# Merged key and value projections, an earlier sign mask, and gathers that stream up to 128 value columns

**Profiler page.** One profiled execution on the slowest core, in us unless ns is written; L12 is line 12 of the kernel. 1 busy time (PEld: TensorE's weight loads), 2 busy tenths in 40 slices (PEclk: granted clock), 3 DMA queues, 4 the chain that ended last, 5 costly groups with the idle time before them and its releaser, 6 DMA issues.

```text
span 643.9 us, 7056 instructions
## 1 busy us (share of the span) xinstructions
PE 574.4 (89%) x2500; PEld 368.8 (57%) x2500; DVE 397.1 (62%) x715; ACT 212.4 (33%) x365; POOL 188.8 (29%) x177
## 2 busy tenths in 40 slices
PE   0689899599989989999999999996985997999997
PEld 0334357345535745678778865863322754668886
DVE  7978995999686476245364276536798656564220
ACT  0332100376575456512345055600323611212120
POOL 1100000432134230602924027327370654611000
PEclk9999999797997779999999999997988898999999
DMA  8500100000000000000200000000000000000000
GB/s 326 201 0 0 74 1 1 1 17 16 2 17 13 5 2 2 0 2 1 85 1 0 2 1 1 0 1 0 1 1 0 1 2 0 2 0 1 34 0 33
DMA packets 7106, 13.57 MB, mean 21 GB/s; under 512 B 2032, under 2 KB 5152, under 8 KB 6432
## 3 DMA queue, kind: packets, MB, share of 16 engines
q1 hardware_dynamic: 4480, 7.83, 3.6%
q10 hardware_dynamic: 2592, 5.30, 2.2%
HBM read 11.03 MB, written 1.05 MB: 19 GB/s over the span
## 4 chain that ended last, share of the span: by engine, by line
PE 70%; DVE 17%; ACT 5%; issue 5%; POOL 2%; DMA 1%; DVEq 0%; SPq 0%; POOLq 0%; ACTq 0%
PE bank L1554 20%; PE bank L1643 18%; PE bank L1510 5%; PE bank L1760 5%; PE bank L1568 4%; PE bank L1701 2%; PE bank L1589 2%; PE bank L1719 2%; DVE U L1113 2%; DVE XH L1153 2%; PE bank L1499 2%; DVE U L1120 2%; DVE U L1440 1%; ACT U L930 1%; PE bank L1660 1%
## 5 line engine op out<-in xcount | busy, mean ns | idle before, releaser
L780 POOL TENSOR_TENSOR U<-HT,U 128x512 f32<-128x512 f32 x54 | 59.5, 1124 | 76.3 <-DVE HT L1460 35.1
L794 POOL TENSOR_TENSOR RSTD<-VEPS,NHALF 128x4 f32<-128x4 f32 x12 | 14.0, 1166 | 189.2 <-DVE VEPS L1142 189.2
L1760 PE MATMUL bank<-U 128*128 128x512 f32 x96 | 50.5, 635 | 12.8 <-DVE bank L1373 4.9
L1643 PE MATMUL bank<-WDN,HT 128*128 128x256 f32 x256 | 56.6, 379 | 0.0
L1554 PE MATMUL bank<-XTH,WUGH 128*128 128x512 f32 x128 | 55.5, 434 | 0.0
L1305 DVE SCALAR_TENSOR_TENSOR HT<-bank,WSUG,SG 128x512 f32<-128x512 f32 x32 | 23.9, 750 | 48.4 <-PE bank L1554 39.7
L1643 PEld LDWEIGHTS bank<-WDN,HT 128*128 128x128 f32 x256 | 48.5, 190 | 7.9 <-issue 1.4
L1373 DVE TENSOR_TENSOR bank<-bank,U 128x512 f32<-128x512 f32 x54 | 37.6, 698 | 24.4 <-PE bank L1760 20.8
L1554 PE MATMUL bank<-XTL,WUGH 128*128 128x512 f32 x128 | 50.4, 394 | 0.0
L1554 PE MATMUL bank<-XTH,WUGL 128*128 128x512 f32 x128 | 50.3, 393 | 0.0
L1554 PE MATMUL bank<-XT,WGHOST 128*128 128x512 f32 (+1 forms) x96 | 43.0, 596 | 4.7 <-DVE WGHOST L1125 2.1
(11 more groups left out here) (210 smaller groups left out, 1127.5 us busy)
## 6 DMA issues: line engine op xcount, KB each, us to landing
U<-in_w_ug ACTq DMA_DIRECT2D x2, 1024.0 KB, 11.2
U<-in_w_in SPq DMA_DIRECT2D x1, 1344.0 KB, 5.7
U<-in_gu_idx SPq DMA_DIRECT2D x1, 1120.0 KB, 14.5
X<-in_x SPq DMA_DIRECT2D x2, 512.0 KB, 14.3
WDN<-in_w_dn ACTq DMA_DIRECT2D x2, 512.0 KB, 13.8
U<-in_w_qkv SPq DMA_DIRECT2D x1, 1024.0 KB, 4.6
U<-HT SPq DMA_DIRECT2D x16, 64.0 KB, 2.0
CST<-in_cst ACTq DMA_DIRECT2D x1, 892.0 KB, 12.0
```

The lines of the kernel that those rows point to most:

```text
L780: nc.gpsimd.tensor_tensor(W[n % WBUFS].rearrange("p (h c) -> p h c", c=HP), xd, ft.unsqueeze(2).to_broadcast([P, NH, HP]), ALU.mult).then_ ...
L1643: ins = nc.tensor.matmul(dst[:, i * D:(i + 1) * D], lhs(2 * j + i), rhs, start=(m == 0 and i == 0), stop=(m == last and i == 1), skip_grou ...
L1760: done(nc.tensor.matmul(dst[:, :], GM4[:, t, lv, :], W[n % WBUFS] if lv else XDT[b][:, t, :], start=(t == 0 and lv == LEVELS - 1), stop=Tr ...
```

**Timings so far.**

| what | value |
|---|---|
| median of 3 runs | 642.48 us |
| the profiled execution's own time | 645.73 us |
| its span in the profile | 643.9 us |
| TensorE products busy | 574.4 us, 89% of the span, 2500 instructions |
| TensorE weight loads busy | 368.8 us, 57% |
| VectorE busy | 397.1 us, 62% |
| ScalarE busy | 212.4 us, 33% |
| GpSimd busy | 188.8 us, 29% |
| mean granted TensorE clock | 0.947 of full speed |

**Task.**

```python
q = jnp.einsum('bsd,hd->bhs', x, Wq)
keys = jnp.einsum('bsd,hd->bhs', x, Wk)
v = jnp.einsum('bsd,ed->bse', x, Wv).reshape(B, S, H, dv).transpose(0, 2, 1, 3)
k_idx = jnp.argsort(keys, axis=-1)
...
top_keys = k_sorted[:, :, -k:]
bot_keys = k_sorted[:, :, :k]
...
attn_top = jax.nn.softmax(q[..., None] * top_keys[:, :, None, :], axis=-1)
attn_bot = jax.nn.softmax(q[..., None] * bot_keys[:, :, None, :], axis=-1)
...
out = q_pos * out_top + (1.0 - q_pos) * out_bot
out = out.transpose(0, 2, 1, 3).reshape(B, S, H * dv)
return jnp.einsum('bsd,ed->bse', out, Wo)
```

**Change tried.** The weights of keys and of each value channel are no longer doubled: one projection holds all 128 heads, and ScalarE copies each half of it into both rows of its set, in four copies instead of two per projection. A sequence has five projections (k, v0, v1, q0, q1) instead of eight; the number of copies is the same. A new semaphore lets VectorE begin on the first set's keys after two of the four copies. "clear" is placed ahead of the first residual sum and no longer waits for the first normalization. In "gather" each product streams the columns of its own group and of up to three following ones; the columns of the following groups are overwritten by those groups' own products. The steps between the sets' scores have another order.

```diff
-    out += tail(0, m0=4) + [("resid", 0), ("stats", 2)] + tail(1, 1, 0, 4) + tail(1, m0=4) + [("xhat", 2), ("front", 2)]
-    out += [("resid", 1), ("stats", 3)] + proj(0, "k0") + [("xhat", 3), ("clear",)] + keys(0, 0, 1, 2, 3) + [("front", 3)]
-    out += proj(0, "v00", "v01") + [("turn", 0)] + proj(0, "k1", "q0") + [("perm", 0), ("cast", 0, 0), ("hots", 0)]
-    out += proj(0, "v10", "v11") + [("lay", 0), ("cast", 0, 1)] + proj(0, "q1") + [("qt", 0)] + proj(1, "k0")
-    out += keys(1, 0, 1) + [("qm", 0)] + keys(1, 2, 3)
+    out += tail(0, m0=4) + [("clear",), ("resid", 0), ("stats", 2)] + tail(1, 1, 0, 4) + tail(1, m0=4) + [("xhat", 2), ("front", 2)]
+    out += [("resid", 1), ("stats", 3)] + proj(0, "k") + [("xhat", 3)] + keys(0, 0, 1, 2, 3) + proj(0, "v0", "v1") + [("front", 3)]
+    out += [("turn", 0)] + proj(0, "q0", "q1") + [("qt", 0), ("perm", 0)] + proj(1, "k") + [("cast", 0, 0), ("hots", 0)] + proj(1, "v0")
+    out += [("lay", 0), ("cast", 0, 1)] + keys(1, 0, 1) + [("qm", 0)] + keys(1, 2, 3)

     steps = {
-        (0, 0): [("gather", 0, 0), ("gather", 0, 1), ("turn", 1), ("cast", 1, 0), ("hots", 1), ("lay", 1)] + proj(1, "v00", "v01")
-                + [("cast", 1, 1), ("values", 0)],
-        (0, 1): [("perm", 1)] + proj(1, "k1") + keys(2, 0, 1),
+        (0, 0): proj(1, "v1") + [("gather", 0, 0), ("gather", 0, 1), ("turn", 1), ("cast", 1, 0), ("hots", 1), ("lay", 1)]
+                + proj(1, "q0") + [("cast", 1, 1), ("values", 0)],
+        (0, 1): [("perm", 1)] + proj(1, "q1") + [("qt", 1)] + keys(2, 0, 1) + [("qm", 1)],
         (0, 2): [("gather", 1, 0)] + keys(2, 2, 3) + [("turn", 2), ("hots", 2)],
-        (0, 3): [("gather", 1, 1), ("cast", 2, 0), ("lay", 2)] + proj(1, "v10") + [("values", 1), ("cast", 2, 1)],
-        (1, 0): proj(1, "v11") + [("perm", 2)] + keys(3, 0, 1),
-        (1, 1): proj(1, "q0") + keys(3, 2, 3) + [("combine", 0), ("turn", 3), ("hots", 3)],
-        (1, 2): [("gather", 2, 0)],
-        (1, 3): [("gather", 2, 1), ("lay", 3), ("cast", 3, 0)] + proj(1, "q1") + [("qt", 1), ("values", 2), ("qm", 1), ("cast", 3, 1)],
-        (2, 0): [("gather", 3, 0), ("gather", 3, 1), ("values", 3), ("perm", 3)],
+        (0, 3): [("gather", 1, 1), ("cast", 2, 0), ("lay", 2), ("values", 1), ("cast", 2, 1)],
+        (1, 0): [("perm", 2)] + keys(3, 0, 1),
+        (1, 1): [("gather", 2, 0), ("gather", 2, 1), ("turn", 3)] + keys(3, 2, 3) + [("hots", 3), ("cast", 3, 0), ("lay", 3), ("values", 2)],
+        (1, 2): [("cast", 3, 1), ("combine", 0)],
+        (1, 3): [("gather", 3, 0)],
+        (2, 0): [("gather", 3, 1), ("values", 3), ("perm", 3)],
         (2, 1): [("combine", 1), ("gsplit", 0), ("gsplit", 1)],
         (2, 2): [("gsplit", 2), ("gsplit", 3)],
-        (2, 3): [("oT", 0)] + end(2) + [("stats", 4), ("xhat", 4)],
-        (3, 0): [("gsplit", 4), ("gsplit", 5)],
-        (3, 1): [("front", 4), ("combine", 2)],
+        (2, 3): [("oT", 0), ("gsplit", 4), ("gsplit", 5)],
+        (3, 0): end(2) + [("stats", 4), ("xhat", 4)],
+        (3, 1): [("combine", 2)],
+        (3, 2): [("front", 4)],
     }
...
-PROJ = ("k0", "v00", "v01", "k1", "v10", "v11", "q0", "q1")
+PROJ = ("k", "v0", "v1", "q0", "q1")
...
                 copied(pool, "foldug", 7)
-                pool.wait_ge(xhat_ready, T * (NORMS.index(2) + 1))
                 nc.gpsimd.memset(OHB, 0.0).then_inc(oh_zero, 1)
...
-                link(nc.scalar.activation(dst[lo, ::-1], src[lo, :], ACT.Copy))
-                nc.scalar.activation(dst[hi, :], src[hi, :], ACT.Copy, scale=scale).then_inc(emptied(name, b), 1)
+                lo, hi = slice(0, 64), slice(64, P)
+                for s, heads in enumerate((lo, hi)):
+                    dst, scale = (KEYS[b][s], -1.0) if name == "k" else (V[b][s][int(name[1])], 1.0)
+                    link(nc.scalar.activation(dst[lo, ::-1], src[heads, :], ACT.Copy))
+                    ins = nc.scalar.activation(dst[hi, :], src[heads, :], ACT.Copy, scale=scale)
+                    if s == 0 and name == "k":
+                        ins.then_inc(first_keys, 1)
+                        act.wait_ge(first_keys, b + 1)
+                    elif s == 0:
+                        link(ins)
+                ins.then_inc(emptied(name, b), 1)
...
                 if r == 0:
-                    copied(dve, f"k{s}", b)
+                    if s == 0:
+                        dve.wait_ge(first_keys, b + 1)
+                    else:
+                        copied(dve, "k", b)
...
-                v3 = [v.rearrange("p (c a g) -> p c a g", c=2, a=16) for v in V3]
+                v3 = [v.rearrange("p (ca g) -> p g ca", g=G32) for v in V3]
                 ohb = OHB.rearrange("p (k j g) -> p g (k j)", g=G32, k=4)
                 dst = begin("gat", n, i)
                 for g in range(16):
-                    gg = 16 * i + g
+                    gg, wide = 16 * i + g, min(4, 16 - g)
                     for k in range(3):
-                        ins = nc.tensor.matmul(dst[:, g * 32:(g + 1) * 32], ohb[:, gg],
-                                               v3[k][:, :, :, gg], start=(k == 0), stop=(k == 2))
+                        ins = nc.tensor.matmul(dst[:, g * 32:(g + wide) * 32], ohb[:, gg],
+                                               v3[k][:, gg:gg + wide, :], start=(k == 0), stop=(k == 2), skip_group_check=True)
...
-    w_qkv = np.concatenate([wq[64 * s + quad_heads()].T for s in range(SETS)] + [dup(wk, 0), dup(wk, 1)]
-                           + [dup(wvh[:, c], s) for s in range(SETS) for c in range(2)], axis=1)
+    w_qkv = np.concatenate([wk.T, wvh[:, 0].T, wvh[:, 1].T] + [wq[64 * s + quad_heads()].T for s in range(SETS)], axis=1)
```

More of the change, by code:

```diff
@@ L451, in program @@
         cur[0] = 0
-        WQKV = part(KD * 8 * P).rearrange("p (k n) -> p k n", k=KD)
+        WQKV = part(KD * len(PROJ) * P).rearrange("p (k n) -> p k n", k=KD)
         WQT = part(KD * P).rearrange("p (k n) -> p k n", k=KD)
@@ L456, in program @@
         HIGHG = [U[:, cur_v + i * CHUNK:cur_v + (i + 1) * CHUNK] for i in range(2)]
-        assert cur_v + 2 * CHUNK <= cur[0]
         QS = [[part(S) for _ in range(SETS)] for _ in range(B)]
+        assert cur_v + 2 * CHUNK <= cur[0] - B * SETS * S + S
         KEYS = [[part(S) for _ in range(SETS)] for _ in range(B)]
@@ L551, in program @@
         nega_ready = sem("nega_ready")
+        first_keys = sem("first_keys")
         oh_zero = sem("oh_zero")
@@ L890, in take_projection @@
             def take_projection(b, name):
-                lo, hi = slice(0, 64), slice(64, P)
                 src = full(act, name, b)
-                s = int(name[1])
                 if name[0] == "q":
@@ L897, in take_projection @@
                         act.wait_ge(tables_in, 16)
-                    nc.scalar.activation(QS[b][s], src[:, :], ACT.Relu, scale=SIDE).then_inc(emptied(name, b), 1)
+                    nc.scalar.activation(QS[b][int(name[1])], src[:, :], ACT.Relu, scale=SIDE).then_inc(emptied(name, b), 1)
                     return
[L900 to L903, removed]
-                link(nc.scalar.activation(dst[lo, ::-1], src[lo, :], ACT.Copy))
-                nc.scalar.activation(dst[hi, :], src[hi, :], ACT.Copy, scale=scale).then_inc(emptied(name, b), 1)
+                lo, hi = slice(0, 64), slice(64, P)
[9 more added lines that the diff above has]
+                ins.then_inc(emptied(name, b), 1)
             def silu_gate(p, m):
@@ L1252, in turn_values @@
                 for c in range(2):
-                    copied(dve, f"v{s}{c}", b)
+                    copied(dve, f"v{c}", b)
                     ins = nc.vector.transpose(vb[:, c, :, :], V[b][s][c].rearrange("p (a b) -> p a b", b=32))
@@ L1506, in projection @@
                     copied(pe, "xT", B + b, k)
-                at = {"q0": 0, "q1": 1, "k0": 2, "k1": 3, "v00": 4, "v01": 5, "v10": 6, "v11": 7}[n]
+                at = PROJ.index(n)
                 dst = begin(n, b)
@@ L1795, in spread @@
         return np.ascontiguousarray(np.broadcast_to(v, (P, v.shape[0])))
-    def dup(w, s):
-        return np.concatenate([w[64 * s:64 * s + 64]] * 2, axis=0).T
     wq, wk, wv = inp["L0_attn_Wq"], inp["L0_attn_Wk"], inp["L0_attn_Wv"]
     wvh = wv.reshape(HEADS, 2, D)
-    w_qkv = np.concatenate([wq[64 * s + quad_heads()].T for s in range(SETS)] + [dup(wk, 0), dup(wk, 1)]
-                           + [dup(wvh[:, c], s) for s in range(SETS) for c in range(2)], axis=1)
+    w_qkv = np.concatenate([wk.T, wvh[:, 0].T, wvh[:, 1].T] + [wq[64 * s + quad_heads()].T for s in range(SETS)], axis=1)
     order = np.array([64 * s + 32 * q + 2 * g + e for s in range(SETS) for g in range(GR) for q in range(2) for e in range(2)])
```

**Effect.** The kernel now needs 7.0% more time.

The changed kernel takes 687.26 us (median of 4 runs, 685.30 to 689.17) against 642.38 us (4 runs): a ratio of 1.070, with a 95% interval of 1.066 to 1.074, or 45 us slower. The profiled execution took 688.38 us, with a span of 686.6 us and a mean granted clock of 0.905 instead of 0.947.

The account below looks back on a forecast made before the run. Until about 220 us TensorE's projections and gathers were taken to carry most of the attention's path, handing over with VectorE's key searches; 642.5 - 4.1 (memset) - 13.8 (projections) + 3 (ScalarE's copies) gave about 627.5 us, range 616 to 639.

Parts of the forecast that it names:

- The step that failed: Attention gathers: up to four times the columns would cost little more at full clock, since columns did not set the rate.
- The counts I had read: Gather products per 5 us in the profile before: 64 at the full clock, 74 at half of it.
- every way to slower together: Whole kernel: slower by over 0.5% for any reason, chance 0.07.
- The way to slower that I did name: Gathers: columns set the rate at half the clock, doubling their 28.4 us on the path, giving 653 us.
- The gain: Attention, about 98 to 260 us: 4.1 us from the earlier memset plus 13.8 us of projections, less 3 us given back.
- the two savings: Attention: key search begins 4.1 us earlier with the memset moved; 24 of 64 projection instructions go, saving 13.8 us of TensorE.
- The part given back: First gather: ScalarE's copies, as many as before, are now last to arrive, costing 3 us.
- The guess that more streaming may keep the clock up: Behind the gathers: wider streaming may keep the clock up where it had been 0.50; not counted.

**Why the prediction was wrong.**

I had forecast 627.5 us (616 to 639), faster with a chance of 0.86; the kernel took 687.3 us, 45 us more than before. The main cause is that the wide gathers stream columns that lie 64 bytes apart (strided). Each such column costs 1.66 ns, so that a product of 128 columns takes 233 ns where one of 32 took 74 ns, and all of them are on the path: 81.6 us in the chain of waits that ended last instead of 28.0 us. With the same products, up to 128 columns wide, reading columns side by side (other columns than the reference needs), and nothing else changed, the kernel took 627.35 us.

- **The step that failed: from a rate that did not follow the clock I concluded that the columns did not set it, and that the wide products would cost little more.** I put them at nothing in the sum, and they cost 55.3 us: that much less the kernel took with the products narrow again and the rest of the change kept (632.0 us). The counts I had read, 64 products in 5 us at the full clock and 74 at half of it, were no clean rates, since the first stretch held other products too; by the chain of waits before, 48 narrow products took 3.52 us at the full clock and 96 took 6.90 us at a mean clock of 0.54, or 73 and 72 ns each. That shows only that the clock didn't set the rate. I took it for granted that streaming goes by the clock. With columns 64 bytes apart it doesn't: a wide product took 232 ns at a granted clock of 1.00 and 231 ns at 0.50. A rate independent of the clock was thus no sign that the columns were free. Of the 74 ns of a narrow product, 32 x 1.66 = 53 ns can be put down to the columns.
- **What the rows of before did bound.** A narrow product took about 73 ns, so a column cost at most 73 / 32 = 2.3 ns, and 128 of them up to 292 ns, four times as much. The question whether 73 ns was a floor or the columns' time was open, and it was worth up to 84 us (three more times 28 us); the 0.07 that I gave to every way to slower together was too little for it.
- **The way to slower that I did name was undersized and tied to the wrong condition.** I said that, at half the clock, the columns could set the rate and double the gathers, giving 653 us (without the 3 us that I gave back elsewhere). They nearly tripled, at either clock.
- **The gain was about right.** With only the wide products taken back the kernel took 632.0 us, 11.4 us below the 643.4 us of before (8 to 13 us by the interval); I had counted 14.9 us. The normalization that had taken 5.46 us beside GpSimd's memset takes 1.38 us once the memset runs earlier, and the key search begins at 117.08 us instead of 121.30 us, 4.2 us earlier where I had said 4.1. Projections fall from 36.9 us to 21.5 us busy in that run. No run takes the two savings apart, so what each is worth in the 11.4 us stays open.
- **The part given back points the right way, but its size is partly luck.** I had said that ScalarE's copies would hold up the first gather and cost 3 of the 4.1 us. With only the wide products taken back, the first gather starts at 142.35 us against 143.60 us before, a lead of 1.25 us; I had expected 4.1 - 3 = 1.1 us. The chain of waits there runs through ScalarE from 127.88 to 138.46 us, but through splits, the masks' layout and the first exponentials as well as the copies, and then through a projection of 3.75 us that now stands ahead of the gather and that I had not counted. TensorE is busy for only 4.25 of the 10 us from 130 us on (VectorE 9.70, ScalarE 8.75). The stretch of that run, with busy us of TensorE, weight loads, VectorE, ScalarE and GpSimd, then the clock:

```profile
130.00:140.00 10.00, 4.25 (x10) 1.44 (x11) 9.70 (x22) 8.75 (x12) 4.25 (x2) 0.72 0.11 26
```

- **The guess that more streaming may keep the clock up, which I left out of the sum, came out only for columns side by side.** The 0.50 that I had put behind a gather was that of the gather itself (143.6 to 150.5 us); behind it the mean was 0.64. With wide strided products the granted clock fell to 0.50 during the gathers, and the mean over the kernel from 0.947 to 0.905. With the same products side by side it stayed at 1.00 through the first gather and to 152 us behind it, though a later half gather began at 0.50, and the mean was 0.970, against 0.943 with narrow strided products. That execution took 627.35 us, and the four with narrow strided products 630.56 to 634.38 us, so wide products may pay once the data lie right. One execution doesn't settle that, and narrow products with columns side by side were not run: in the side-by-side kernel products of 32, 64 and 96 columns took 58 to 62 ns at the full clock, so part of the gain may need no width.

The Trainium skill states in "Advanced Engine Details and Errata", section "SBUF Cachelines", that lines in SBUF are of 16 bytes, and that a read pattern that goes to a different line at each access is penalized. The traces agree for the streamed columns: with two-byte columns 64 bytes apart a gather took 20.22 us, side by side 6.08 us. No run tried a distance in between, so a limit at 16 bytes is not shown here. For the memset, the Trainium skill states in "SBUF — State Buffer", section "Who interferes with whom", that VectorE in a two-port mode and GpSimd lock each other out of a shared pair of ports. The 5.46 us beside the memset and 1.38 us without it fit that, though no run here names the port.

**What to carry to other kernels.**

Before widening a product, look at how the streamed columns lie: columns 64 bytes apart cost 1.66 ns each here whatever the clock, and a narrow product already paid that price (53 of its 74 ns) without its showing in a comparison of clocks. A rate that doesn't follow the clock shows only that the clock isn't the limit; it doesn't tell which of the other costs is, so take the worst case from the rows (time per product over its columns) and give it weight if the group is on the path. And columns that are streamed only to be overwritten must be free in their own engine's time; here they cost nearly five times what the rest of the change gained.

**What the runs showed of the hardware that was not expected.**

- Streaming bfloat16 columns 64 bytes apart takes 1.66 ns per column plus 21 ns per product, at 2.4 GHz and at 1.2 GHz alike (widths of 32, 64 and 128: 74, 127 and 233 ns; one of 128 by its starts 232 and 231 ns). Side by side, one of 128 columns takes 64 ns at 2.4 GHz and 106 ns at 1.2 GHz, and one of 32 to 96 columns 58 to 62 ns at 2.4 GHz.
- The weight loads of the same products read their 128 columns 64 bytes apart as well, and did not slow down in the same way: with the streamed columns side by side, load and product together went at 63 ns a pair.
- A TensorE that is counted as busy without a gap can still lose its clock: in the wide strided gathers the granted clock went from 1.00 to 0.50 within a half gather of 10.24 us, and in the first gather it was 0.50 from 146 us to the end at 162.9 us, whereas it stayed at 1.00 through the whole first gather of the same shapes with the columns side by side.
